# Node pass of layer 0: other lags of its stages, and another order of them on all engines

**Profiler page.** One profiled execution on the slowest core, in us unless ns is written; L12 is line 12 of the kernel. 1 busy time (PEld: TensorE's weight loads), 2 busy tenths in 40 slices (PEclk: granted clock), 3 DMA queues, 4 the chain that ended last, 5 costly groups with the idle time before them and its releaser, 6 DMA issues. The chain is left out here.

```text
span 7472.2 us, 138716 instructions
## 1 busy us (share of the span) xinstructions
PE 5888.2 (79%) x33864; PEld 4312.4 (58%) x33864; DVE 6147.2 (82%) x19726; ACT 3479.9 (47%) x8144; POOL 5020.3 (67%) x5696
## 2 busy tenths in 40 slices
PE   7777777776777777767777767777599999999999
PEld 3566666665766666654444333434366666666666
DVE  8777777776988888877777777777799999999998
ACT  0355555555333333324333333333366666666665
POOL 0366666666777777766777777777466666666665
PEclk9899999998999999986666665656799999999999
DMA  6255555554333333321111111211122222222221
GB/s 287 84 167 168 168 167 166 165 168 146 86 86 89 92 92 92 92 78 45 48 49 50 52 51 52 53 52 50 50 75 73 72 72 72 74 74 72 72 72 61
DMA packets 613027, 697.00 MB, mean 93 GB/s; under 512 B 181024, under 2 KB 384967, under 8 KB 609355
## 3 DMA queue, kind: packets, MB, share of 16 engines
q1 hardware_dynamic: 531402, 531.56, 22.2%
q0 software_dynamic: 81536, 164.42, 8.1%
HBM read 349.94 MB, written 361.29 MB: 95 GB/s over the span
## 5 line engine op out<-in xcount | busy, mean ns | idle before, releaser
L1157 POOL DMA_INDIRECT e_rows<-x,e_gidx x784 | 789.6, 1007 | 295.0 <-issue 210.7
L609 DVE TENSOR_TENSOR e_prod<-e_wide,e_ps_aggs 128x2048 f32<-128x2048 f32 x392 | 877.9, 2281 | 25.3 <-ACT e_ps_aggs L566 23.8
L655 PE MATMUL e_ps_sum<-ident,e_prod 128*128 128x128 f32 x6272 | 783.8, 279 | 117.8 <-DVE e_prod L609 94.1
L1786 PEld LDWEIGHTS n_ps_y<-n_w,n_hidden 128*128 128x128 f32 x6272 | 776.4, 191 | 141.1 <-issue 95.6
L1786 PE MATMUL n_ps_y<-n_w,n_hidden 128*128 128x128 f32 x6272 | 846.1, 281 | 0.0
L655 PEld LDWEIGHTS e_ps_sum<-ident,e_prod 128*128 128x128 f32 x6272 | 707.1, 144 | 183.5 <-DVE e_prod L609 182.8
L1781 PE MATMUL n_ps_hid<-n_x3T,n_w 128*128 128x512 f32 x1568 | 791.9, 607 | 0.2 <-ACT n_x3T L1569 0.2
L1515 POOL TENSOR_TENSOR n_scales<-n_spreads,n_half 128x8 f32<-128x8 f32 x196 | 320.6, 1636 | 662.5 <-DVE n_spreads L1683 662.5
L1587 ACT ACTIVATE n_normed<-n_rectified,n_shift,n_scales 128x128 f32<-128x128 f32 x784 | 323.0, 482 | 508.3 <-POOL n_shift L1517 508.3
L1178 POOL DMA_INDIRECT attended<-e_outrow,e_sidx x392 | 395.6, 1009 | 209.4 <-issue 92.0
L1575 ACT ACTIVATE n_hidden<-n_ps_hid,n_b 128x512 f32<-128x512 f32 x784 | 510.8, 675 | 51.0 <-PE n_ps_hid L1781 44.9
(11 more groups left out here) (276 smaller groups left out, 16913.1 us busy)
## 6 DMA issues: line engine op xcount, KB each, us to landing
attended<-pre_zeros SPq DMA_DIRECT2D x28, 1792.0 KB, 43.2
bases<-n_bases SPq DMA_DIRECT2D x196, 256.0 KB, 2.8
wide<-n_softmax SPq DMA_DIRECT2D x196, 256.0 KB, 3.1
x<-n_x SPq DMA_DIRECT2D x196, 256.0 KB, 2.9
wide<-n_x SPq DMA_DIRECT2D x196, 256.0 KB, 3.0
n_rows<-x SPq DMA_DIRECT2D x196, 256.0 KB, 2.6
n_attended<-attended SPq DMA_DIRECT2D x196, 256.0 KB, 2.9
n_rows<-in_x SPq DMA_DIRECT2D x195, 256.0 KB, 2.8
```

The lines of the kernel that those rows point to most:

```text
L609: v.tensor_tensor(prod[:, j, :, :].rearrange("p k (h d) -> p k h d", h=HEADS0), wide[:, slot, j, 0:HM].rearrange("p (h k o) -> p k h o", k ...
L655: last = pe.matmul(tile, prod[:, j, k, :], ident[:, :], start=False, stop=(k == MIX - 1), is_transpose=True)
L1157: pool.indirect_dma_start(rows[:, slot, k, :], None, dram["x1"], bass.IndirectOffsetOnAxis(ap=gidx[:, slot, k:k + 1], axis=0)).then_inc(s_ ...
L1786: last = pe.matmul(p_y[slot % 2][:, j, :], hidden[:, k, j * P:(j + 1) * P], w2[:, k, :], start=False, stop=(k == CH - 1 and j == TILES - 1))
```

**Starting point.**

- Time, median of 3: 7476.37 us (7473.71 to 7481.12)
- Profiled execution, its own time: 7473.45 us
- Its span in the profile: 7472.2 us, 138716 instructions
- Busy over the span: PE 79%, DVE 82%, POOL 67%, ACT 47%
- `nodes0`, first to last `n_x1T` (L903): 294.5 to 1815.1 us: 195 steps, 7.80 us each
- Busy in its 400 us from 1000: PE 306.09, DVE 287.18, POOL 261.71, ACT 234.10
- Granted TensorE clock there: 0.94 of full speed

**Reference program.**

```python
h = jnp.maximum(_layernorm(x, axis=-1), 0.0)
x = x + _L0_gnn_ref(h, edge_index, bases_W, comb_W, comb_b, bias)
# in it:
bases = jnp.einsum('nc,bcd->nbd', x, bases_W).reshape(n, BASES * HEAD_D)   # 4 bases of 16
...
symadd = jax.ops.segment_sum(norm[:, None] * bases[row_sl], col_sl, num_segments=n)
...                                                   # mean, max, std over the edges
w = x @ comb_W + comb_b
w = jax.nn.softmax(w.reshape(n, HEADS, BASES * N_AGG), axis=-1)            # 8 heads of 16
z = jnp.einsum('nhba,nbad->nhd', w, aggs).reshape(n, OUT_C)
return z + bias
```

**Change tried.** Every stage keeps its code. The lags and the places in the lists change: on ScalarE the turned columns come ahead of normalise and belong to the group before it, and the scales come ahead of the totals; on GpSimd the last products come directly after the shifts, one group behind the others; on TensorE the turns come first. On SyncE and VectorE only the lags change.

```diff
-            skewed(sp, GN, (load, 0), (put_bases, 5), (put_softmax, 6), (put_x, 8), peel=2, width=RING)
+            skewed(sp, GN, (load, 0), (put_bases, 6), (put_softmax, 7), (put_x, 9), peel=2, width=RING)
...
-            skewed(pool, GN, (shifts, 1), (scaled_bases, 2), (softmaxes, 3), (residuals, 3), (products_last, 3), width=RING)
+            skewed(pool, GN, (shifts, 1), (products_last, 5), (scaled_bases, 4), (softmaxes, 4), (residuals, 4), width=RING)
...
-            skewed(act, GN, (exponents, 3), (normalise, 1), (finish, 5), (copy_bases, 2), (columns, 1), (totals, 4), (scales, 0), width=RING)
+            skewed(act, GN, (exponents, 4), (columns, 2), (normalise, 1), (finish, 6), (copy_bases, 3), (scales, 0), (totals, 5), width=RING)
...
-            skewed(v, GN, (row_moments, 0), (weight_sums, 3), (self_weights, 3), (products, 3), (tops, 2), (shift_down, 2), width=RING)
+            skewed(v, GN, (row_moments, 0), (weight_sums, 4), (self_weights, 4), (products, 4), (tops, 3), (shift_down, 3), width=RING)
...
-            skewed(pe, GN, (project, 2), (rows_back, 5), (turns, 1), (total, 4), width=RING)
+            skewed(pe, GN, (turns, 2), (project, 3), (rows_back, 6), (total, 5), width=RING)
```

**Estimate beforehand.** Layer 0's node pass was taken as bound by a ring of waits, 7.8 us a step, falling to 6.15: 195 steps save 322 us, filling returns 6, so 7476 - 316 = 7160 us, range 7090 to 7260.

**After the run.** Change in run time: -2.9%.

| | before | changed |
|---|---|---|
| Time, median | 7477.26 us (4 runs) | 7256.52 us (4 runs, 7252.86 to 7260.23) |
| Ratio to before | | 0.9705, 95% interval 0.9688 to 0.9722 |
| Span of the profiled execution | 7472.2 us | 7252.9 us |

A forecast was written before the change was run, and what follows sets the result against it.

The forecast's parts named there:

- The ring: Layer 0's node pass: waits from normalise through finish, base copies, GpSimd's work and shift to the next normalise, 7.90 us.
- every hand-over of the ring gets a whole group of distance: Layer 0's node pass: with the new lags each engine uses rows or bases made one step earlier, removing these waits.
- What sets the new step: Layer 0's node pass: engine needs without the waits, TensorE 6.0, VectorE 5.9, GpSimd 5.3, ScalarE 4.7 us; 6.15 taken.
- one of three limits: Layer 0's node pass: three limits at 5.9 to 6.0 us a group jostle each other, so 6.15 was taken.
- The ring over the store of x1: Layer 0's node pass: from GpSimd's kept rows over the x1 store, 12 us over two groups, 6.0 a group.
- The 5.9: VectorE in layer 0's node pass: 5.6 us busy plus about 0.3 of its own short waits per group.
- The sum, 7476 - 316: Whole kernel: 195 steps x (7.80 - 6.15) = 322 us less, 6 given back, leaving 7160 us.
- one more step of filling: Layer 0's node pass: the new lags need one more step to fill, giving back 6 us of the gain.
- a store ring of 6.6 us a step: Layer 0's node pass: the two-group ring held up by stores, 6.6 us a step, kernel at 7250 us.
- Full clock with VectorE as the limit: Layer 0's node pass: TensorE at full clock and VectorE limiting the step, kernel at 7100 us.
- The clock: TensorE in layer 0's node pass: clock 0.62 instead of 0.94, 9.1 us a group, about 7725 us; slower had chance 0.04.

**Why the prediction held in the layer-0 pass and missed 97 us elsewhere.**

**Main cause of the measured time.** In layer 0's node pass the step fell from 7.80 to 6.19 us, 313 us over 195 steps, because a ring of waits through ScalarE and GpSimd was opened. 97 us of that were lost in layer 1's node pass: the new lags put one VectorE instruction more ahead of that pass's loop, and VectorE then stood 3.0 us at each turn of it while code was fetched. Taking one VectorE instruction out of the changed kernel (GpSimd wrote the row of ones in its place) gave 7162 us; putting one into the kernel before gave 7578 us instead of 7475.

**The ring (right).** The prediction said that normalise, finish, copy of the bases, GpSimd's 4.8 us of work and the next shift form a ring of 7.90 us. Moving only GpSimd's last products, 2.17 us, out of it brought the step to 6.19 us and the kernel to 7164 us. That every hand-over of the ring gets a whole group of distance was too much said: the shift and the normalise that reads it have lag 1 both before and in the changed kernel.

**That all parts of the change are wanted (not so).** The prediction gave the distance of a group and the products' new place as one remedy. Either was enough: the new place alone gave 6.19 us a step, all the rest of the change with GpSimd's old order 6.17. Which of the new lags does it in the second case was not tried apart.

**What sets the new step (6.15 forecast, 6.19 measured; right in size, partly in reason).** TensorE was put down as one of three limits, at 6.0 us. That figure held the slow clock of the kernel before. In the changed pass the granted clock is 1.00 and TensorE is busy 354 of 400 us, about 5.5 us a group. The ring over the store of x1, forecast at 6.0 us, shows as a wait of 1.8 us a group; with a third x1 buffer the wait went, and the step only fell to 6.09, as VectorE was then at 392 of 400 us with its short waits. So VectorE, forecast at 5.9, is the likely limit near 6.1; that is read from the window, as no kernel with less work on VectorE was run. The 5.9 took its busy time as fixed at 5.6 us a group. It did not stay so: a product of 128x32 on VectorE that always took 0.20 us before took 0.30 on average in the changed kernel and 0.64 with the third buffer, where the long ones end together with a GpSimd instruction that ran beside them.

**The sum, 7476 - 316 (the step that failed).** It took everything outside the layer-0 pass as unchanged. The term that was missing is the +97.4 us of layer 1's node pass; with its code again in a harmless place the kernel takes 7162 us, 2 off the forecast 7160. That it is so near is in part luck: the pass gave 313 us and not 322, and the 6 us put down for one more step of filling did not come, as the first `n_x1T` started 3.7 us earlier and not later. The measured 7256.5 us lies in the range of 7090 to 7260 by luck as well, as its upper end was drawn for another reason, a store ring of 6.6 us a step. Full clock with VectorE as the limit was named too, at 7100 us; the clock did come, and the pass still took 6.19 us a step.

**How the loop loses its code.** The changed kernel fetches 277 instruction packets in all, the one before 53, and nearly all of the difference lies in the last pass, where 198 came in 40 turns, five a turn, two of them inside each gap of 3.0 us. Forty more VectorE instructions ahead of the loop ended the stalls again, with 52 packets in all and 7165 us: the place of the loop decides, not the amount of code. All eight kernels fall in line: at the old place and forty-one instructions further (four kernels) the pass took 2104 to 2111 us without such a gap, one instruction further (four kernels) 2206 to 2208 us with 45 of them. The Trainium skill, in "Runtime: NRT & Kernel Launch", section "Instruction fetch mechanics", says that an engine other than TensorE keeps two blocks of 256 instructions, and that a taken branch to a block outside of them has to wait for the fetch. By that figure, as an estimate, a loop of 293 instructions fits into two such blocks at 220 of 256 places and reaches into a third at the 36 others, which follow each other. The three places tried agree with it: the old one did not stall, one further did, and forty-one further, past the 36, did not. The size of the blocks itself was not measured here, and one number does not fit: the same section has the code refilled in blocks of 16 KiB, and five packets of 8.2 KB a turn are two and a half of those.

**The clock (the named way to end slower; it did not come).** TensorE, denser, was feared to be granted 0.62 as in the edge pass of layer 1. It was granted 1.00, up from 0.94. Before, it stood idle 1.84 us a group waiting for normalise, and behind some of those gaps its transposing matmuls of the kept rows took 0.42 instead of 0.27 us; in the changed pass, from 1000 to 1400 us, no gap ahead of its matmuls is over 1.3 us and none of these matmuls took 0.42. That the shorter gaps are the reason for the higher clock fits this and was not tried by itself.

**What to carry to other kernels.**

When a pass is far over the busy time of each of its engines, write down the ring that returns to the same instruction, and take one long stage out of it, or give its hand-overs a step of distance: either was worth some 313 us here, and both together no more. A change that alters the length of one loop's code shifts the code of every later loop of that engine. So split the measured gain by pass, and where an untouched pass has grown, look for idle time put down to "issue" at a loop's first instruction and for more packets on the instruction queue; then shift the code before judging the change: one instruction fewer and forty more both worked here.

**What the hardware showed that was not expected.**

- One instruction more or less on VectorE, ahead of a loop of 293, moved the time by 94 us (7256.5 to 7162.2) and by 102 us (7475.3 to 7577.8). In the slower kernels each turn of the loop, about 45 us long, fetched some 40 KB of code and stood 3.0 us.
- Of 3.05 us of stall a turn only 2.2 reached the time (137.4 us in 45 stalls, and 97.4 us more for the pass): 0.9 us were made up in the rest of the turn. Where was not tried.
- With the waits of the pass removed, the mean granted clock of TensorE rose from 0.94 to 1.00 although it worked more (354 instead of 306 of 400 us).
- A VectorE product of 128x32 took 0.20 us, or up to 1.07 us when a GpSimd instruction of 1.06 us ran beside it; from 1000 to 1400 us none of the 51 in the kernel before was long, 15 of 64 in the changed kernel and 33 of 65 with three x1 buffers, and each long one ended within 0.06 us of a GpSimd instruction. Why this one is held and its neighbours are not was not tried.
